# Routed expert jobs in pairs, with the short parts of the down product in two row tiles of the array

**Profiler page.** The page is one execution under the profiler, slowest core; times in us unless marked ns, Lnnn a source line. Parts: engine busy times, 40 slices in busy tenths (PEclk is TensorE's granted clock), DMA queues, the critical chain, the costliest instruction groups (busy, mean ns, idle before and its releaser), DMA issues. The chain is left out here.

```text
span 1346.2 us, 25079 instructions
## 1 busy us (share of the span) xinstructions
PE 1218.7 (91%) x7096; PEld 771.1 (57%) x7096; DVE 824.9 (61%) x2200; ACT 634.9 (47%) x1768; POOL 623.6 (46%) x719
## 2 busy tenths in 40 slices
PE   2599999887899999999999999997999999999998
PEld 1234344333466656666566666665777777777775
DVE  6788888884566766676766676654534343333445
ACT  1156677665455555555554545443433333333332
POOL 4334444533332554455454454442336565656561
PEclk9999999989999999999999999999999999999999
DMA  8344454417995020202000000002946666666667
GB/s 309 91 105 117 112 120 110 106 39 223 351 354 170 30 65 21 72 30 64 29 30 29 26 30 23 24 26 94 340 75 106 107 108 104 110 105 108 106 94 203
DMA packets 140842, 146.91 MB, mean 109 GB/s; under 512 B 13544, under 2 KB 132936, under 8 KB 140456
## 3 DMA queue, kind: packets, MB, share of 16 engines
q1 hardware_dynamic: 116648, 114.74, 29.8%
q0 software_dynamic: 24064, 30.57, 13.6%
HBM read 68.70 MB, written 76.16 MB: 108 GB/s over the span
## 5 line engine op out<-in xcount | busy, mean ns | idle before, releaser
L1985 POOL DMA_INDIRECT token_sums<-h_results,h_rows x128 | 197.0, 1539 | 159.1 <-DVE h_results L1964 108.0
L607 ACT ACTIVATE probs<-ps_prob 128x512 f32<-128x512 f32 x256 | 147.8, 597 | 79.0 <-PE ps_prob L302 76.7
L492 DVE TENSOR_REDUCE top<-ps_score 128x2 f32<-128x512 f32 x256 | 168.9, 681 | 17.4 <-PE ps_score L302 15.3
L1813 PE MATMUL h_ps_gu<-w_gu,h_x_t 128*128 x512 | 172.9, 460 | 0.1
L1826 ACT ACTIVATE h_act_gate<-h_ps_gu 128x176 f32<-128x176 f32 x160 | 50.7, 317 | 252.7 <-PE h_ps_gu L1813 252.7
L1947 DVE TENSOR_TENSOR h_h<-h_ps_gu,h_act_gate 128x176 f32<-128x176 f32 x160 | 54.7, 342 | 150.9 <-ACT h_act_gate L1826 144.3
L1803 PE MATMUL h_ps_y<-w_down,h_h_t 88*128 x512 | 134.5, 385 | 0.0
L1215 PE MATMUL g_ps_proj<-w_q,g_x_t 128*128 128x512 f32 x256 | 121.6, 597 | 9.6 <-ACT g_values L1536 9.6
L1277 PE MATMUL g_ps_x<-w_o,g_out_t 128*128 128x256 f32 x512 | 121.3, 380 | 0.9 <-ACT g_out_t L1556 0.9
L302 PE MATMUL ps_score<-k_stack,q_stack 48*128 48x256 bf16 x512 | 95.6, 293 | 25.5 <-DVE top L492 15.7
L1071 POOL DMA_INDIRECT expert_rows<-r_xn,r_send_row x96 | 99.6, 1037 | 37.7 <-issue 24.4
(11 more groups left out here) (253 smaller groups left out, 2519.2 us busy)
## 6 DMA issues: line engine op xcount, KB each, us to landing
expert_rows<-empty SPq DMA_DIRECT2D x3, 6800.0 KB, 25.5
h_rows<-expert_rows SPq DMA_DIRECT2D x128, 136.0 KB, 2.6
stack_scratch<-parts SPq DMA_DIRECT2D x192, 64.0 KB, 2.1
w_gu<-in_d_gu SPq DMA_DIRECT2D x32, 352.0 KB
q_stack<-stack_scratch SPq DMA_DIRECT2D x32, 192.0 KB, 3.3
k_stack<-stack_scratch SPq DMA_DIRECT2D x32, 192.0 KB, 4.3
expert_rows<-empty SPq DMA_DIRECT2D x1, 5848.0 KB, 43.2
w_down<-in_d_down SPq DMA_DIRECT2D x8, 704.0 KB
```

The costliest lines, as they stand in the source:

```text
L492: dve.tensor_reduce(top[:, b % 2, half, j, 2 * couple:2 * couple + 2], ps_score[j][:, :].rearrange("p (k n) -> p k n", k=2), AX, ALU.max). ...
L607: act.activation(probs[:, couple % 2, half, j], ps_prob[j][:, :].rearrange("p (k n) -> p k n", k=2), ACT.Exp, scale=float(HD0) ** -0.5).th ...
L1813: mm = pe.matmul(ps_gu[s % 2][:, 0:2 * FE].unsqueeze(1), x_t[:, (turns(s) - 1) % 2, k, :], up_weights(s, k), start=(k == 0), stop=(k == KE ...
L1985: pool.indirect_dma_start(keep.sums[n % 2][:, :], bass.IndirectOffsetOnAxis(ap=rows[:, n % ROWS_AHEAD, :].bitcast(U32)[:, ROW_TOKEN:ROW_TO ...
```

**Timings so far.**

| what | value |
| --- | --- |
| median time, 3 runs | 1354.0 us |
| the profiled execution | 1348.11 us, span 1346.2 us |
| TensorE busy over the span | 1218.7 us (91%) |
| TensorE busy from 1100 to 1150 us, amid the routed jobs | 49.69 us of 50.00, granted clock 1.00 |
| VectorE, ScalarE, GpSimd busy in the same 50 us | 19.91, 17.55, 29.88 us |
| share of the DMA engines in the same 50 us | 0.64 |
| chain that ended last | TensorE 29%: h_ps_gu 14%, h_ps_y 10%, h_ps_turn 3%, h_ps_h 2% |

**Reference program.**

```python
scores = jax.nn.softmax(x2d @ wg_router.T, axis=-1)
topk_w, topk_idx = jax.lax.top_k(scores, TOP_K)
topk_w = topk_w / (jnp.sum(topk_w, axis=-1, keepdims=True) + 1e-20)
...
xe = jnp.zeros((E, C, D), x2d.dtype).at[flat_idx, safe_pos].add(x_rep)
g = jnp.einsum('ecd,edf->ecf', xe, w_gate)
u = jnp.einsum('ecd,edf->ecf', xe, w_up)
ye = jnp.einsum('ecf,efd->ecd', jax.nn.silu(g) * u, w_down)
y_tok = ye[flat_idx, safe_pos] * vmask
y = jnp.sum(y_tok.reshape(T, TOP_K, D) * topk_w[..., None], axis=1)
sh = jax.nn.silu(x2d @ ws_gate) * (x2d @ ws_up) @ ws_down
return y + sh
```

**Change tried.** The 176 hidden channels of a routed job are no longer cut into 88 and 88. An even job is cut into a rest of 48 and a full part of 128, an odd job into a full part of 112 and a rest of 64; both transposes are now 128 channels wide and overlap. The two jobs of a pair come down together: first both full parts, with all 256 columns, and then the two rests, each as two halves of 128 columns, even, odd, even, odd. The even rests lie in rows 0 to 47 of the array, the odd ones in rows 64 to 127. The down weights of the odd rest are loaded from memory for every pair into a buffer of three pairs (rest_down), 64 KB each. The tokens of a routed job are turned in the step before, and ScalarE copies them out after the hidden channels. TensorE reads one word of the table for every four jobs. The token rows have 6 places in place of 8, come free when they are turned and their weights found, and VectorE copies the token numbers aside for GpSimd. VectorE reads the results of a pair in one step.

```diff
-FH = FE // 2
+TOKENS = 8
+
+FIRST, FROM = 112, FE - 128
...
-ROWS_AHEAD = 8
+ROWS_AHEAD = 6
...
-                    for k in range(2):
-                        sp.dma_start(keep.w_down[:, group, k, :],
-                                     w.down_e[group, k * FH:(k + 1) * FH, :].rearrange("e p n -> p e n")).then_inc(weights_in[b // 2 - 2], 16)
+                    for k, (at, end) in enumerate(((0, FIRST), (FROM, FE))):
+                        sp.dma_start(keep.w_down[0:end - at, group, k, :],
+                                     w.down_e[group, at:end, :].rearrange("e p n -> p e n")).then_inc(weights_in[b // 2 - 2], 16)
...
+        rest_down = sb("rest_down", [P, ROWS_AHEAD // 2, D])
+        token_of = sb("token_of", [P, TOKENS, 1], U32)
...
+        def turned_in(s):
+            jobs = [s] if s < ROUTED else [s, s + 1] if s == ROUTED else [s + 1]
+            return [job for job in jobs if turns_itself(job)]
...
-                return [(s % 2 * FE + k * FH, FH) for k in range(2)]
+                return [(s % 2 * FE, P), (s % 2 * FE + FROM, P)]
...
-                    sp.wait_ge(added[n % 2], 16 * ((n - ROWS_AHEAD) // 2 + 1))
+                    sp.wait_ge(x_turned, turns(ROUTED + n - ROWS_AHEAD))
+                    sp.wait_ge(weight_step, 2 * (n - ROWS_AHEAD) + 1)
                 if n >= 4:
-                    sp.wait_ge(rows_in[n % 4], 16 * (n // 4))
+                    sp.wait_ge(rows_in[n % 4], came_in(n % 4) * (n // 4))
                 sp.dma_start(rows[:, n % ROWS_AHEAD, :], keep.rows[bass.ds(row, P), :]).then_inc(rows_in[n % 4], 16)
+                if n % 2:
+                    if n >= ROWS_AHEAD:
+                        sp.wait_ge(down_done, ROUTED + n - ROWS_AHEAD + 1)
+                    row = sp.value_load(keep.rest_rows[0:1, n // 2:n // 2 + 1], min_val=0, max_val=(EXPERTS - 1) * FE + FIRST)
+                    sp.dma_start(rest_down[FIRST - FROM:P, n // 2 % (ROWS_AHEAD // 2), :],
+                                 w.down_e.rearrange("e f n -> (e f) n")[bass.ds(row, FE - FIRST), :]).then_inc(rows_in[n % 4], 16)
...
             def load_experts(quad):
-                for which in range(2):
-                    word = pe.value_load(keep.job_experts[0:1, which, quad:quad + 1], min_val=0, max_val=PACK ** 4 - 1)
-                    for k in range(4):
-                        e = (word >> (k * PACK_BITS)) & (PACK - 1)
-                        job_experts[which, k] = e.with_bounds(min_val=0, max_val=EXPERTS - 1)
-
-            def up_weights(s, k):
+                word = pe.value_load(keep.job_experts[0:1, quad:quad + 1], min_val=0, max_val=PACK ** 4 - 1)
+                for k in range(4):
+                    e = (word >> (k * PACK_BITS)) & (PACK - 1)
+                    job_experts[quad % 2, k] = e.with_bounds(min_val=0, max_val=EXPERTS - 1)
+
+            def expert(s):
+                n = s - ROUTED
+                return bass.ds(job_experts[n // 4 % 2, n % 4], 1)
+
...
+            def gate_up(s):
...
+                if not shared(s) and n % 4 == 0:
+                    load_experts(n // 4)
...
+            def rest(s):
+                return (0, slice(0, FROM)) if s % 2 == 0 else (1, slice(FIRST - FROM, P))
+
+            def rest_weights(s, columns):
+                if s % 2 == 0:
+                    return keep.w_down[0:FROM, expert(s), 0, columns]
+                return rest_down[FIRST - FROM:P, (s - ROUTED) // 2 % (ROWS_AHEAD // 2), columns].unsqueeze(1)
+
+            def pair_comes_down(s):
+                for job in (s, s + 1):
+                    pe.wait_ge(h_t_ready, job + 1)
+                    pe.wait_ge(y_read, result_of(job) - 1)
+                    part, of = (1, slice(0, P)) if job % 2 == 0 else (0, slice(0, FIRST))
+                    pe.matmul(ps_y[result_of(job) % 2][:, 0:D].unsqueeze(1), h_t[of, job % 2, part, :],
+                              keep.w_down[of, expert(job), part, :], start=True, stop=False)
+                for half in range(2):
+                    for job in (s, s + 1):
+                        part, of = rest(job)
+                        mm = pe.matmul(ps_y[result_of(job) % 2][:, half * P:(half + 1) * P].unsqueeze(1), h_t[of, job % 2, part, :],
+                                       rest_weights(job, slice(half * P, (half + 1) * P)), start=False, stop=(half == 1))
+                        if half:
+                            mm.then_inc(down_done, 1)
...
+                if ROUTED + 2 <= s < LATE + SHARED + 2:
+                    if (s - ROUTED) % 2 == 0:
+
+                        if s == ROUTED + 2:
+                            come_down(s - 3)
+                        else:
+                            pair_comes_down(s - 4)
+                        for step in (s, s + 1):
+                            turn_hidden(step - 2)
+                            for job in turned_in(step):
+                                turn_tokens(job)
+                            if step == LATE + SHARED + 1:
+                                come_down(LATE)
+                            gate_up(step)
+                    continue
...
+                if s > ROUTED:
+                    for job in turned_in(s):
+                        tokens_out(job)
...
+                dve.tensor_copy(token_of[:, n % TOKENS, :], of.bitcast(U32)[:, ROW_TOKEN:ROW_TOKEN + 1])
...
+                for j in (s - 4, s - 3):
+                    if j < 0 or (j == s - 4) != (not shared(j) and j % 2 == 0):
+                        continue
...
-                                        bass.IndirectOffsetOnAxis(ap=rows[:, n % ROWS_AHEAD, :].bitcast(U32)[:, ROW_TOKEN:ROW_TOKEN + 1], axis=0),
+                                        bass.IndirectOffsetOnAxis(ap=token_of[:, n % TOKENS, :], axis=0),
...
-            keep.w_down = ctx.enter_context(nc.sbuf_tensor("w_down", [FH, EXPERTS, 2, D], F32, side="right"))
+            keep.w_down = ctx.enter_context(nc.sbuf_tensor("w_down", [P, EXPERTS, 2, D], F32, side="right"))
```

More of the change, by code:

```diff
@@ L41 @@
 PACK = 1 << PACK_BITS
-QUADS = (ROUTED_JOBS + 3 + 3) // 4
+QUADS = ROUTED_JOBS // 4
 def after(eng, sem, count):
@@ L1628, in layer1_experts @@
         passed = scratch[0:EXPERTS, P:3 * P].rearrange("p (a n) -> p a n", a=2)
-        experts = scratch[0:1, 4 * P:4 * P + (QUADS + 2) * 4].rearrange("p (q k) -> p q k", k=4)
-        packed = scratch[0:1, 6 * P:6 * P + 2 * QUADS].rearrange("p (w q) -> p w q", w=2)
+        experts = scratch[0:1, 4 * P:4 * P + ROUTED_JOBS]
+        packed = scratch[0:1, 6 * P:6 * P + QUADS]
         r, last = keep.route, NB - 1
@@ L1643, in layer1_experts @@
         weight_step, x_done, out_done = sem("weight_step"), sem("x_done"), sem("out_done")
-        scratch_made, table_step = sem("scratch_made"), sem("table_step")
-        TABLE = 23
+        table_step = sem("table_step")
+        TABLE = 21
         block = ctx.enter_context(nc.Block())
@@ L1682, in last_of, with came_in @@
             return LATE + SHARED * (t - EARLY_BATCHES - ROUTED_JOBS) - 1
+        def turned_in(s):
+            jobs = [s] if s < ROUTED else [s, s + 1] if s == ROUTED else [s + 1]
+            return [job for job in jobs if turns_itself(job)]
         def parts_of(s):
             if not shared(s):
-                return [(s % 2 * FE + k * FH, FH) for k in range(2)]
+                return [(s % 2 * FE, P), (s % 2 * FE + FROM, P)]
             return [(0, HEAD)] if expert_of(s) == 0 else [(HEAD + k * P, P) for k in range(2)]
         h_flat = h[:, :, :].rearrange("p s f -> p (s f)")
+        def came_in(n):
+            return 32 if n % 2 else 16
         def turn_bank(t):
@@ L1732, in load_experts @@
             def load_experts(quad):
-                for which in range(2):
-                    word = pe.value_load(keep.job_experts[0:1, which, quad:quad + 1], min_val=0, max_val=PACK ** 4 - 1)
-                    for k in range(4):
-                        e = (word >> (k * PACK_BITS)) & (PACK - 1)
-                        job_experts[which, k] = e.with_bounds(min_val=0, max_val=EXPERTS - 1)
-            def up_weights(s, k):
-                if shared(s):
-                    return keep.shared_gu[:, expert_of(s):expert_of(s) + 1, k, :]
-                return keep.w_gu[:, bass.ds(job_experts[0, s % 4], 1), k, :]
@@ new lines, in expert, with turn_tokens @@
+            def expert(s):
+                n = s - ROUTED
+                return bass.ds(job_experts[n // 4 % 2, n % 4], 1)
+            def turn_tokens(s):
+                t = turns(s)
+                if shared(s):
+                    pe.wait_ge(xs_ready, batch_of(s) + 1)
+                    tokens = xs[:, batch_of(s) % 2]
+                else:
+                    n = s - ROUTED
+                    pe.wait_ge(rows_in[n % 4], came_in(n % 4) * (n // 4 + 1))
+                    tokens = rows[:, n % ROWS_AHEAD]
+                after(pe, x_t_ready, t - 1 if t <= EARLY_BATCHES else t - 2)
+                for k in range(KE):
```

(95 more changed lines are left out.)

**Effect.** Change in run time: -0.56%.

The kernel after took 1344.22 us (median of 6 runs, 1342.04 to 1347.13), against 1351.76 us for the kernel before (6 runs, 1349.3 to 1354.6). The ratio is 0.9944, with a 95% interval of 0.9928 to 0.996: 7.5 us faster, where 7 us were forecast. The terms of the sum did not come out that way, as the trace shows.

What follows compares the result with a forecast made beforehand. TensorE was taken to bound the routed jobs, busy 49.69 of 50 us. Row tiles at 2 us and the table read at 5 us summed to 7 us, 1354 to 1347 us, with a range of 1332 to 1361 us.

Steps and rivals of the forecast that it cites:

- the table read: TensorE's table read costs 0.34 us per four jobs, 11 us in all; one word for two gives back half, 5 us.
- the row tiles: Down products of a pair: 0.33 us saved by tiling the rests, some 0.03 us net, 2 us over 64 pairs.
- eight short instructions of a pair's rests: Down products of the rests, 128 columns, about 0.11 us each: three hidden, five left, 0.54 us.
- The changes between the full and the tiled array: TensorE around the rests: 0.2 us with its own load exposed, 0.1 us more for the array to empty before it.
- The strongest case against the change: Rests: weight loads follow each other, eight instructions take 0.87 us, nothing saved, about 1368 us; chance of slower overall 0.23.
- everything else lies beside TensorE: Extra row loads, wider transposes and reading both results in one step lie beside TensorE; no time counted for them.

**Why the time came out as forecast and its terms did not.**

The kernel became 7.5 us faster (ratio 0.9944), and 7 us were forecast: 5 us from the table read, 2 us from the row tiles, and nothing for all else. All three were off. The read gave about 11 us and the tiles about 4 us, and a chain of additions in memory, put at nothing, took back about 9 us. That they cancel is luck.

**The main cause of the gain is the table read.** TensorE reads the experts of four jobs from a table into registers. Two words did so before, one does now. The step with the read took 2.83 us where the others take 2.49 us. The prediction gave half of that 0.34 us back, 5 us in all, since one word stays. In fact the whole of it went. The kernel before with nothing changed but two reads made one has every step at 2.49 us and takes 1343.89 us beside 1355.19 us (ratio 0.9906, 0.9876 to 0.9936), at least as much as the full change gains; its routed jobs take 318.4 us in place of 330.0. The mechanism was right, the size was half. That run takes away the second word's unpacking into registers together with its read, so which of the two held TensorE up is open. Why one word hides wholly where two did not was not tried either; a busy TensorE may cover a first part of the wait, but that is only argued.

**The row tiles gain, and a little more than forecast.** It was said that of the eight short instructions of a pair's rests three would be hidden and five would take 0.54 us, because the two instructions of a product stand in order. The trace has all eight start in twos, so four are hidden, and the four that are left are worth 0.44 us at 0.11 us each: that step was wrong. The changes between the full and the tiled array were put at 0.3 us a pair. They measure 0.34 us: the rests begin 0.09 us after the full parts should end (1151.91 plus 0.87 against 1152.87), their first step is 0.10 us longer than the others (0.21 us; its weight load starts with it and not ahead of it), the transposes come 0.10 us late (1153.52 after a last start at 1153.31), and take 0.05 us longer (0.27 us to the next two, which start at 1153.79, against 0.22). The Trainium skill says in "TensorEngine Tiling (Array Packing)", Key Properties, that a change of tiling mode drains TensorE and that different tiles can load weights and multiply in parallel. The trace agrees with both: the two changes take 0.34 us, and weight loads of both tiles start at 1152.98 us. All in all the tiles are worth 4.4 us with the additions out of the way (347.3 against 351.7 us from the first routed job to the end, with and without tiles, with a third table of sums in both so that no addition holds anything up), where 2 us were forecast; the medians of these two runs, 1337.57 and 1339.13 us, lie 1.6 us apart with intervals that overlap, so the 4.4 us rest on the profiled executions and on the pace, 4.91 us for a pair against 4.97. The strongest case against the change, that weight loads would keep the tiles apart, did not come.

**The step that failed is that everything else lies beside TensorE.** The prediction named the extra loads of the rests and put them off the path, because the other engines had room; the additions in memory stood in none of its terms. It read busy shares and not the chain between them. GpSimd adds the results of a job to one of two tables in memory, and an addition waits until the last one in its table has landed, some 4 us after its start, and starts itself 0.8 us later. From 1199 to 1260 us of the kernel after, additions in one table start 5.09 us apart in the mean, and TensorE wants one in each table for every 4.91 us. The four places of results fill up, VectorE waits 34.8 us in all for additions, and at the end the last shared jobs wait for the sums: one step takes 7.11 us. The sign stood in the trace before: GpSimd waited there 28 times, 38.4 us in all, for an addition to land, at 5.15 us for a pair. With a third table, and no other change but the part of the sums that it leaves out, the stretch from the first routed job to the end falls from 356.6 to 347.3 us and the kernel takes 1337.57 us beside 1355.19 (ratio 0.9868). So 9.3 us went to that chain, 3.2 us in the routed jobs and 6.1 us behind them. The Trainium skill gives the reason for the wait in "DMA: Bandwidth & Descriptors", rules for kernel authors: an accumulating DMA beside another access to the same bytes can lose a write, so the earlier one's semaphore is waited for. No run here took the wait away; the third table only spread it.

**It took two things to make the chain bind.** With tiles but the 64 KB loads of the rests cut to one row, so that the odd rests meet weights of other experts, the stretch is 348.6 us. Without tiles but with the loads it is 353.3 us, against 351.7 us without both. Each alone costs 1.3 to 1.6 us, both together 9.3 us. These are single executions: between the medians of the two runs without tiles lie 2.2 us, and their intervals overlap. The median time to landing from 1200 to 1290 us is 4.2 us in the kernel after, and also 4.2 us with tiles and short loads, where little is held up. The mean tells more, since in a serial chain every late landing counts. Of the additions whose landing the trace keeps, the mean from start to landing in these 90 us, with the 0.81 us to the next start, gives as an estimate of the shortest cycle 5.08 us in the kernel after, 4.93 us with tiles and short loads, 5.01 us without tiles but with the loads, and 4.73 us without both. TensorE wants 4.91 us with tiles and 4.97 us without. So only the kernel after lies clearly above its pace, by 0.17 us a pair, the two others stand at the edge, and the last has room. Each mean is of 17 to 35 additions in one execution, and why a landing takes longer beside the loads is open.

The account: the read gives 11.6 us, the new order of pairs and tokens 0.6 us more (318.4 to 317.8), the tiles 4.4 us, together 16.6; the chain takes back 9.3; 7.3 us are left in the profiled runs, 7.5 in the medians. The row tiles with the loads that they need do not seem to pay in this kernel: without them, all else kept, the ratio is 0.9907 (0.9879 to 0.9934), and with them 0.9944 (0.9928 to 0.996). The intervals overlap by a hair; the profiled stretches, 351.7 and 356.6 us, point the same way.

**What to carry to other kernels.**

Before a busy engine is made faster, look for the serial chain next in length, a transfer that waits for the one before it, and compare its cycle with the new pace. A busy share of 0.64 says nothing of that; a landing of some 4 us and 0.8 us to the next start, set beside the 4.91 us that TensorE would want, does. Where a tuned pipeline has one step in four longer than the rest, test that alone: here one word of the table less was worth 11 us, and the whole change 7.5. And a total that comes out as forecast proves none of its terms; take them apart.

**What was not expected of the hardware.**

Two words read into TensorE's registers and unpacked there held its step up by 0.34 us, and one word at the same place by nothing that the trace shows (steps of 2.49 us throughout): the cost is not proportional to the number of words.

Float32 products in two row tiles started in twos at every step, after the first 0.11 us for two instructions of 128 columns, though each product is two instructions and the kernel issues a whole product for one tile before the other. Going into the tiled array and back cost 0.34 us in all, as long as three such steps.

The stretch ahead of the changed part differed between single executions by more than the change is worth: the first routed gate-and-up started at 982.34 us in the kernel before and at 991.37 us in the same kernel with one word read, which does not differ until then. Which part of it is chance and which the larger down weights that the kernels with tiles load was not separated. From the last routed job on the runs without a hold-up agree closely: 33.9 us for the rest in five of the eight.
